# Block down projection as fp32r split products, and a tile of its own for the token numbers

## The edit

The down weights of each expert are now staged and split into an fp32r part and its rest, like gate and up (four more staged pieces of two experts each), so that a row of `expert_weights` has 2304 numbers instead of 1920. The block's hidden values are split as well: ScalarE writes `dA_hi` and `dC`, VectorE subtracts to `dA_lo` and the other half of `dC`. The down projection is five fp32r products per 108 tokens instead of two plain ones. `bhid` has one buffer instead of two. VectorE copies the token numbers to `idx`, the additions read them there, and the load of the next rows waits for the last transpose and for the gates of the earlier block, not for its additions. The order lists of all engines are new (not shown; the same steps, and dAhi, dChi, dAlo, dClo).

```diff
             def block_down(j, n):
                 p = (j.z + n) % 2
-                wait(pe, s_bhm, j.at(3, n + 1))
-                wait(pe, s_bht, j.at(3, n + 1))
+                wait(pe, s_dAlo, j.at(3, n + 1))
+                wait(pe, s_dClo, j.at(3, n + 1))
                 wait(pe, s_y, j.at(3, n))
...
-                w = wb[n][:, :].bitcast(F32)
+                A_hi, C_hi, A_lo, C_lo = (wb[n][:, 1536 + D * k:1536 + D * (k + 1)] for k in range(4))
                 for t in range(4):
                     dst = acc[0:TM, t // 2, D * (t % 2):D * (t % 2 + 1)]
                     tok = slice(TM * t, TM * (t + 1))
-                    mm(dst, bhid[:, p, 0, tok], w[:, 1536:1536 + D], True, False)
-                    last = mm(dst, bhid[:, p, 1, tok], w[:, 1536 + D:WX], False, True)
+                    mm(dst, dA_hi[:, p, tok], A_hi, True, False)
+                    mm(dst, dA_hi[:, p, tok], A_lo, False, False)
+                    mm(dst, dA_lo[:, p, tok], A_hi, False, False)
+                    mm(dst, dC[:, p, tok], C_hi, False, False)
+                    last = mm(dst, dC[:, p, tok], C_lo, False, True)
                 last.then_inc(s_bdown, 1)
...
+            def hidden_hi(j, n, part):
+                p = (j.z + n) % 2
+                wait(act, s_bdown, j.at(3, n - 1))
+                if part == 0:
+                    wait(act, s_bhm, j.at(3, n + 1))
+                    act.activation(dA_hi[:, p, :], bhid[:, 0, :], ACT.Copy).then_inc(s_dAhi, 1)
+                else:
+                    wait(act, s_bht, j.at(3, n + 1))
+                    act.activation(dC[R:P, p, :], bhid[R:P, 1, :], ACT.Copy).then_inc(s_dChi, 1)
...
+            def hidden_lo(j, n, part):
                 p = (j.z + n) % 2
+                if part == 0:
+                    split_lo(dA_lo[:, p, :], bhid[:, 0, :], dA_hi[:, p, :], s_dAhi, j.at(3, n + 1), s_dAlo)
+                else:
+                    split_lo(dC[0:R, p, :], bhid[R:P, 1, :], dC[R:P, p, :], s_dChi, j.at(3, n + 1), s_dClo)
...
 (load_rows)
-                           (s_add, j.at(192, 64 * n - 128)))
+                           (s_job["bTC"], j.at(3, n - 2)), (s_bgk, j.at(3, n - 2)))
...
 (add_block)
-                    pool.indirect_dma_start(out_rows, bass.IndirectOffsetOnAxis(ap=rows[n][0:TM, t, ROW - 1:ROW].bitcast(U32), axis=0),
+                    pool.indirect_dma_start(out_rows, bass.IndirectOffsetOnAxis(ap=idx[0:TM, j.z, n, t:t + 1], axis=0),
                                             y[0:TM, p, t, :], None, compute_op=ALU.add).then_inc(s_add, 16)
...
 (block_gates)
+                wait(dve, s_add, j.at(192, 64 * (n + 1) - 384))
+                dve.tensor_copy(idx[0:TM, j.z, n, :], r[:, :, ROW - 1].bitcast(U32))
```

More of the change, by code:

```diff
@@ L21 @@
 PE_ORDER = (
[10 rows of a table removed]
[10 rows of a table added]
 )
 DVE_ORDER = (
[10 rows of a table removed]
[11 rows of a table added]
 )
 ACT_ORDER = (
[8 rows of a table removed]
[8 rows of a table added]
 )
 POOL_ORDER = (
-    "scat:0@-1 badd:2@-5 addy:0:0@0 addy:0:1@0 rstd:0@1 addy:1:0@0 addy:1:1@0 scat:1@-1 scanin@0 "
-    "badd:0@-4 tscat@-1 rstdf:0@0 rstd:1@1 rstdf:1@0 badd:1@-4 "
+    "badd:1@-5 addy:0:0@0 addy:0:1@0 badd:2@-5 addy:1:0@0 addy:1:1@0 rstd:0@1 scat:0@-1 scanin@0 "
+    "rstd:1@1 scat:1@-1 tscat@-1 rstdf:0@0 badd:0@-4 rstdf:1@0 "
 )
 SP_ORDER = (
[4 rows of a table removed]
[4 rows of a table added]
 )
 HI_ORDER = (
-    "norm:0@0 mixAhi:0@0 inev:0:0@0 inev:0:0@0 yzev:1:1@0 normf:0@0 inev:0:1@1 yzev:1:0@1 norm:0@2 "
-    "normf:0@1 silu:0@1 yzev:0:1@2 "
+    "norm:0@0 norm:0@0 csilu:0:0@0 inev:1:0@0 yzev:1:1@0 exp1@0 mlpChi:0@0 inev:1:0@1 yzev:0:1@1 "
+    "silu:3@0 dsev@1 exp1@1 mlpChi:0@1 inev:1:0@2 yzev:0:1@2 silu:3@1 "
 )
@@ L71 @@
 BLOCK_OPS = ("tbl", "rows", "wts", "bTA", "bTC", "bAhi", "bChi", "bAlo", "bClo", "bgate", "bup", "btail", "bsm", "bst", "bhm", "bht",
-             "bdown", "bgk", "ysc", "badd")
+             "dAhi", "dChi", "dAlo", "dClo", "bdown", "bgk", "ysc", "badd")
 class Index:
@@ L135, in build @@
     CAP = TOK + BLK
-    WX = 1920
+    WX = 2304
     LAST_FULL = 3 * NG
@@ L239, in build @@
         xC = sb("xC", [P, 2, BLK], F32R)
-        bhid = sb("bhid", [P, 2, 2, BLK])
+        bhid = sb("bhid", [P, 2, BLK])
+        dA_hi = sb("dA_hi", [P, 2, BLK], F32R)
+        dA_lo = sb("dA_lo", [P, 2, BLK], F32R)
+        dC = sb("dC", [P, 2, BLK], F32R)
         y = sb("y", [P, 2, 4, D])
         gk = sb("gk", [P, 2, 2, 4])
+        idx = sb("idx", [P, 2, 3, 4], U32)
         tb = sb("tb", [1, 2, 12], U32)
@@ L249, in build @@
         y_flat = y[:, :, :, :].rearrange("p a j d -> p (a j d)")
-        bhid_flat = bhid[:, :, :, :].rearrange("p a t l -> p (a t l)")
+        bhid_flat = bhid[:, :, :].rearrange("p t l -> p (t l)")
         stage = [y_flat[:, 0:4 * D], y_flat[:, 4 * D:8 * D], bhid_flat[:, 0:4 * D]]
@@ L294, in build @@
         s_wx = [sem(f"expert_weights_stored{k}") for k in range(3)]
-        s_wxd = sem("expert_down_stored")
         s_init = sem("table_and_dummy_rows_stored")
@@ L334, in build @@
             "block_gate", "block_up", "block_tail", "block_silu", "block_tail_silu", "block_hidden", "block_tail_hidden", "block_down"))
+        s_dAhi, s_dAlo, s_dChi, s_dClo = (sem(n) for n in ("hiddenA_hi", "hiddenA_lo", "hiddenC_hi", "hiddenC_lo"))
         s_bgc, s_bgk, s_y = sem("block_gate_chain"), sem("block_gates"), sem("block_scaled")
@@ L341, in build @@
         FOLD_COUNT, SMALL_COUNT = 25, 21
-        PIECES = 4 + NE
-        PIECE_AT = [(1, 1), (1, 4), (1, 7), (1, 10)] + [(2, 3), (2, 8), (2, 13), (2, 18), (3, 2), (3, 7), (3, 12), (3, 17)]
-        WXD = 3
+        PIECES = 4 + NE + NE // 2
+        PIECE_AT = [(1, 1), (1, 4), (1, 7), (1, 10)] + [(q, c) for q in (2, 3) for c in (1, 4, 7, 11, 14, 18)]
         block = ctx.enter_context(nc.Block())
@@ L422, in piece_loaded, with pieces_stored @@
             return sum(per[m] for m in range(n % 3, n + 1, 3))
+        def pieces_stored(n):
+            return sum(16 if m < 4 + NE else 32 for m in range(4 + (n - 4) % 3, n, 3))
         def piece_at(n):
@@ L484, in load_weights @@
                 if j.m is None and j.c == 0 and n == 0:
-                    sp.wait_ge(s_wxd, 16 * WXD)
-                    for k in range(3):
-                        sp.wait_ge(s_wx[k], 16 * len(range(k, NE, 3)))
+                    for m in range(PIECES, PIECES + 3):
+                        sp.wait_ge(s_wx[(m - 4) % 3], pieces_stored(m))
                 wait_first(sp, (s_tb[j.z], j.half(32, 32)), (s_bdown, j.at(3, n - 2)))
@@ L506, in load_piece @@
                 e = n - 4
+                if e >= NE:
+                    for k in range(2):
+                        w = w_down[2 * (e - NE) + k]
+                        sp.dma_start(dst[:, 2 * D * k:2 * D * k + D], w[0:P, :]).then_inc(done, 16)
+                        sp.dma_start(dst[:, 2 * D * k + D:2 * D * (k + 1)], both_halves(w[P:D, :])).then_inc(done, 16)
+                    return
                 for k, w in enumerate((w_gate, w_up)):
@@ L510, in load_piece, with store_expert @@
                                  ).then_inc(done, 16)
[L512 to L521, removed]
+            def store_expert(n):
+                sp.wait_ge(s_stage_hi, n + 1)
+                sp.wait_ge(s_stage_lo, n + 1)
+                e, k = n - 4, (n - 4) % 3
+                if e < NE:
+                    sp.dma_start(wx[P * e:P * (e + 1), 0:1536], wb[k][:, 0:1536].bitcast(F32)).then_inc(s_wx[k], 16)
+                    return
+                for m in range(2):
+                    at = 2 * (e - NE) + m
+                    parts = wb[k][:, 0:1536].rearrange("p (s m c) -> p s m c", s=2, m=2)[:, :, m, :]
+                    sp.dma_start(wx[P * at:P * (at + 1), 1536:WX].rearrange("p (s c) -> p s c", s=2), parts.bitcast(F32)).then_inc(s_wx[k], 16)
             def store_constants():
@@ L528, in store_constants @@
                     sp.dma_start(xs[at:at + BLK, :].rearrange("(p j) d -> p j d", j=4), rows[k][0:TM, :, :]).then_inc(s_init, 16)
-                store_down()
             def next_weights(k):
@@ L534, in next_weights @@
                 if k >= 4:
-                    store_expert(k - 4)
+                    store_expert(k)
             def load_tail_table(first, count, at, done):
@@ L544, in tail_rows_load @@
                 if t >= TAIL_ROWS:
-                    sp.wait_ge(s_add, 64 * (LAST_FULL + t - TAIL_ROWS + 1))
+                    sp.wait_ge(s_job["bTC"], LAST_FULL + t - TAIL_ROWS + 1)
+                    sp.wait_ge(s_bgk, LAST_FULL + t - TAIL_ROWS + 1)
                 elif k < 4:
@@ L554, in tail_rows_load @@
                 else:
-                    sp.wait_ge(s_add, 64 * (LAST_FULL - 2 + k - 9))
+                    sp.wait_ge(s_job["bTC"], LAST_FULL - 2 + k - 9)
+                    sp.wait_ge(s_bgk, LAST_FULL - 2 + k - 9)
                 at = sp.value_load(tbt[0:1, 4 * t:4 * t + 1], min_val=0, max_val=NE * CAP)
@@ L572, in first_tail_loads @@
```

(53 more changed lines are left out.)

## The program it belongs to

```python
probs = softmax(x @ router_w)                       # 8 experts, two taken per token
g = silu(einsum('bsd,edh->bseh', x, w_gate))        # D = H = 192
u = einsum('bsd,edh->bseh', x, w_up)
expert_out = einsum('bseh,ehd->bsed', g * u, w_down)
routed = einsum('bse,bsed->bsd', dense_g, expert_out)
shared = (silu(x @ ws_gate) * (x @ ws_up)) @ ws_down
return alpha * shared + (1.0 - alpha) * routed
```

## The kernel as it stood

| | |
|---|---|
| time, median of three | 2638.87 us |
| profiled execution, its own time | 2640.28 us |
| its span | 2638.5 us |
| TensorE matmul busy | 2407.6 us (91%) |
| VectorE busy | 2028.0 us (77%) |
| ScalarE busy | 1291.9 us (49%) |
| GpSimd busy | 1402.6 us (53%) |
| moved by DMA | 402.46 MB, 153 GB/s |

### Profiler output for the unedited kernel

One profiled execution on the slowest core, in us unless ns is written; L12 is line 12 of the kernel. 1 busy time (PEld: TensorE's weight loads), 2 busy tenths in 40 slices (PEclk: granted clock), 3 DMA queues, 4 the chain that ended last, 5 costly groups with the idle time before them and its releaser, 6 DMA issues.

```text
span 2638.5 us, 49996 instructions
## 1 busy us (share of the span) xinstructions
PE 2407.6 (91%) x15479; PEld 2295.4 (87%) x15479; DVE 2028.0 (77%) x7041; ACT 1291.9 (49%) x3176; POOL 1402.6 (53%) x1471
## 2 busy tenths in 40 slices
PE   3478989999999999999999999999999999997773
PEld 2368989999999999999999999999999999996773
DVE  3588987888888888888888888888888888763221
ACT  0355554555555555555555555455555555542331
POOL 1133335555565566655555556556655555565565
PEclk9979999999999999999999999999999999998886
DMA  4454355656555566666566655566655556445761
GB/s 125 144 167 164 121 159 140 163 168 166 157 150 156 155 165 170 172 171 160 159 162 168 171 158 154 144 156 160 172 163 158 160 165 164 96 104 138 192 152 31
DMA packets 347366, 402.46 MB, mean 153 GB/s; under 512 B 58729, under 2 KB 311226, under 8 KB 346974
## 3 DMA queue, kind: packets, MB, share of 16 engines
q1 hardware_dynamic: 254308, 331.36, 39.5%
q0 software_dynamic: 86688, 65.95, 16.0%
q10 hardware_dynamic: 6106, 1.96, 0.4%
HBM read 310.35 MB, written 94.54 MB: 153 GB/s over the span
## 4 chain that ended last, share of the span: by engine, by line
PE 39%; POOL 16%; DVE 14%; DMA 10%; issue 10%; SPq 5%; ACT 4%; POOLq 0%; DVEq 0%; ACTq 0%
PE gu L1449 14%; PE misc L1449 11%; PE acc L1449 11%; POOL out_dram L742 7%; POOL expert_rows L727 4%; DMA rows<-expert_rows 4%; SPq L447 3%; DMA out_dram<-y,rows 3%; DVE pooled L1071 3%; POOL out_dram L779 2%; POOL h L713 2%; DMA ring<-in_x_dram 2%; PE misc L1555 1%; PE misc L1477 1%; ACT L940 1%
## 5 line engine op out<-in xcount | busy, mean ns | idle before, releaser
L742 POOL DMA_INDIRECT out_dram<-y,rows x360 | 583.9, 1622 | 145.5 <-issue 115.7
L727 POOL DMA_INDIRECT expert_rows<-xnf,pos x384 | 397.8, 1036 | 393.9 <-DVE xnf L1215 272.8
L1071 DVE TENSOR_REDUCE pooled<-ring 128x28 f32<-128x448 f32 x672 | 392.5, 611 | 73.7 <-DMA ring<-in_x_dram 70.1
L1449 PE MATMUL acc<-dnw,hid 128*108 128x192 f32 x2304 | 439.9, 328 | 0.0
L704 POOL TENSOR_TENSOR rstd<-rstd,power 108x3 f32<-108x3 f32 x128 | 125.0, 977 | 483.9 <-DVE negm L1089 483.8
L1449 PEld LDWEIGHTS acc<-dnw,hid 128*108 128x108 f32 x2304 | 373.2, 174 | 2.3
L1100 DVE SCALAR_TENSOR_TENSOR conv<-xin,taps,conv 128x324 f32<-128x324 f32 x576 | 317.5, 555 | 18.8 <-ACT conv L883 5.0
L1449 PE MATMUL acc<-wb,bhid 128*108 128x192 f32 x1680 | 301.7, 335 | 11.0 <-ACT y L953 6.6
L1449 PE MATMUL gu<-mlpA_hi,upA_hi 128*128 128x324 f32 x768 | 300.4, 391 | 0.4 <-DVE bhid L1298 0.4
L1449 PEld LDWEIGHTS acc<-wb,bhid 128*108 128x108 f32 x1680 | 281.7, 179 | 15.4 <-issue 13.0
L934 ACT ACTIVATE hid<-gu 128x324 f32<-128x324 f32 x384 | 167.1, 436 | 248.4 <-PE gu L1449 247.6
(11 more groups left out here) (277 smaller groups left out, 5550.0 us busy)
## 6 DMA issues: line engine op xcount, KB each, us to landing
ring<-in_x_dram SPq DMA_DIRECT2D x1344, 112.0 KB
wb<-expert_weights SPq DMA_DIRECT2D x105, 960.0 KB, 8.5
rows<-expert_rows SPq DMA_DIRECT2D x93, 330.8 KB
out_dram<-res SPq DMA_DIRECT2D x64, 243.0 KB
expert_weights<-wb SPq DMA_DIRECT2D x8, 768.0 KB, 7.3
expert_rows<-xnf,pos POOLq DMA_INDIRECT x384
out_dram<-y,rows POOLq DMA_INDIRECT x372
h<-in_txt_dram SPq DMA_DIRECT2D x64, 81.0 KB
```

The costliest lines, as they stand in the source:

```text
L727: pool.indirect_dma_start(xs[:, :], bass.IndirectOffsetOnAxis(ap=pos[0:TM, q.z, b, 3 * r + m:3 * r + m + 1], axis=0), xnf[0:TM, q.z, b, m, ...
L742: pool.indirect_dma_start(out_rows, bass.IndirectOffsetOnAxis(ap=rows[n][0:TM, t, ROW - 1:ROW].bitcast(U32), axis=0), y[0:TM, p, t, :], No ...
L1071: dve.tensor_reduce(pooled[:, tile, 2 * G * j:2 * G * (j + 1)], ring[:, c % RING, :].rearrange("p (t k) -> p t k", k=PATCH), AX_X, ALU.add ...
L1449: return nc.tensor.matmul(dst, w, m, start=start, stop=stop)
```

## A guess before measuring

The prediction took TensorE to bound the loop until VectorE becomes the limit. From 2639 us it took 68 for cheaper products, added 20 for VectorE waits and 5 for staged weights: 2596 us, range 2560 to 2650.

## Measured

The kernel now needs 1.1% less time.

The changed kernel takes 2611.34 us, the median of four runs (2606.83 to 2628.11); the kernel before, beside it, 2640.18 us. The ratio is 0.9886, with a 95% interval of 0.9844 to 0.9928. The profiled execution took 2611.35 us.

What follows compares the result with a forecast made beforehand.

Steps and rivals of the forecast that it cites:

- in the loop TensorE sets the pace: From 600 to 2300 us TensorE, busy 297 of 300 us, is the limit; matmul time saved comes off until VectorE limits.
- 68 us in 90 blocks: Loop's down projections: 20 fp32r products take 2.0 us instead of 2.76, saving 0.75 us a block, 68 us in all.
- Its main rival: Down projection: fp32r below some width streams four times slower, 6.4 us a block, about 3000 us total; chance one in seven.
- VectorE would be busy about 94% of a shorter iteration: In the loop, two more subtractions and a copy add 1.4 us a block, 126 us, raising VectorE from 86%.
- this would cost 20 us: In the loop, VectorE's nearly full in-order queue makes some waits reach TensorE; 20 us taken back from the gain.
- four more staged weight pieces cost the start 5 us: At the kernel's start, the four extra staged weight pieces add about 5 us.
- the early release does little: In the loop, row buffers released early do little, since TensorE hardly waits for rows there.
- the end stays: The last 140 us are paced by additions to the output, not matmuls (TensorE busy 83 of 140), and stay unchanged.

## Review

### Why the prediction held in its number and not in its reasons

The change made the kernel faster, 2640.2 to 2611.3 us, because of the new lists that set the order of every engine's work, taken together with the early release of the row buffers, and not because the down projection became cheaper. The kernel before with the new lists and the early release of the row buffers, and with its old plain fp32 down projection, takes 2593.6 us, 47 us less than before; the early release alone, with the old lists, takes 2646.7 us, a ratio of 1.0024 that holds no gain. The fp32r down projection, put on top, costs 18 us. (The new lists were not run without the release. By difference they are the gain, but whether they would give it without the release is open.)

- The prediction said that in the loop TensorE sets the pace, so that what is taken off a block's products comes off the kernel, 68 us in 90 blocks. This step failed. With plain products put back into the changed kernel, all else equal, it took 2613.3 us, the same time. The size of the term was near: a block's down projection was priced at 2.0 us against 2.76, a saving of 0.75, and by the same measure, from the first start to the end of the last product, it went from 2.76 to 2.06 us, a saving of 0.70. Starts are 0.095 us apart, where 0.10 was said. The section "LDWEIGHTS (loading the stationary operand)" of the page "TensorE: Matmul & The Clock Gate" in the Trainium skill puts a weight load, in ns, at its columns divided by 1.2; for 108 columns that is an estimate of 90 ns. The spacing in the trace agrees, 0.09 to 0.10 us for 16, 32 and for 192 moving columns, though the record of one such weight load lasts 186 ns; that the load sets the spacing is not shown.
- Its main rival, one chance in seven, was that narrow fp32r products stream four times slower, 0.32 us each. They did not: 0.095 us from start to start.
- Where the saving went: TensorE arrives earlier at the transposes of `zs`, the inputs of the scan. They wait for copies on GpSimd, and these stand behind four additions to the output in GpSimd's list. TensorE's wait there rose from 2.2 to 34.3 us in 21 pairs, and after it the granted clock fell for some microseconds in eight of the 21 pairs, 17.0 us of lost clock in 1500 us against 1.7. When the transposes were moved two steps down TensorE's list, with no other list touched, the wait fell to 9.1 us, the lost clock to 3.4, and the kernel to 2587.2 us. So 24 us of what the wait and the clock had taken came back, with ratios to the kernel before of 0.9795 (0.9753 to 0.9837) against 0.9886 (0.9844 to 0.9928). The section "HAM oscillation — how this bites in real kernels" of the same page of the Trainium skill describes this double payment, a wait and then work at the lower clock; the trace agrees, 3.10 us of waiting were followed by a window of 5 us at a clock of 0.50.
- It said that VectorE would be busy about 94% of a shorter iteration, and that this would cost 20 us. VectorE is busy 1665.7 of 1778.3 us in the loop, 93.7%. Shortening the two new subtractions to 8 columns, which takes some 1 us a block off, gave 2593.7 us, 18 us less with a spread of 25 us, and the intervals overlap (0.9721 to 0.9863 against 0.9844 to 0.9928); in the profiled run the loop was only 5.5 us shorter. What the splitting costs as a whole is clearer: the changed kernel with plain products took 2613.3 us, and the same lists and products without any splitting of hidden values and down weights 2593.6. So the price of 20 us was near. It shows as TensorE's wait for `zs`, 7.9 us against 0.9 in 1500 us, and as clock, 6.8 us lost against none. How much of that comes from VectorE's load is open.
- It said that four more staged weight pieces cost the start 5 us. The start, up to the fifth store of the table, was 18.6 us shorter; with the new lists and the old number of pieces it was 14.9 us shorter. The pieces cost nothing that shows.
- It said that the early release does little: with the old lists it does, 1.0024. It said that the end stays: it was 5.6 us longer.
- It left the new lists out of the sum, as if the same steps in another order had the same time. That is the gap: with the early release they took the loop from 71.77 to 70.42 us a pair with the same products, 34 us in 25 pairs, and the start was 15 us shorter. TensorE's idle time in the 25 pairs went from 22.7 us to 0.9. The other 12 us are busy time of the same products; which step's new place gave them is open.

So 2596 us was near 2611 by luck, because two errors met: 68 us of gain from products that gave none in this order, and some 47 us of gain from lists and release that were not counted.

With the transposes moved, the fp32r down projection is at 2587.2 us against 2593.6 without it; the intervals of the two ratios overlap (0.9753 to 0.9837 and 0.9776 to 0.9826), so whether it pays at all is open. What holds that loop at 70.2 us, when TensorE is idle 25 of 1755 us and VectorE is busy 94.8%, was not tried.

### What to carry to other kernels

When engines walk fixed lists, cheaper work on an engine that is busy 99%, as TensorE was here, may still give nothing back: look one wait further, at what it will meet when it comes there earlier, and whose list that stands in. A diff that re-orders the work is two changes; run the new order with the old arithmetic before giving the arithmetic the credit. To fill a wait, try first to move the waiting step later on the engine that waits, which gave 24 us here; moving the work that stood before the late step on the other engine shifted the wait twice, once at a cost of 14 us and once of 178 us.

### What the hardware did that was not expected

- fp32r products with 192 moving columns and 108 stationary ones start 0.095 us apart, as those with 32 or 16 do; plain fp32 with the same shape takes two records, 0.16 us apart. No penalty for the narrower product was seen.
- VectorE's `sel<-pick,rb` (108x48, two inputs in SBUF) took 0.22 us on average before and 0.70 us after (600 to 2100 us), up to 2.38 us, with the same operands. At 1220.60 it took 1.42 us, begun while GpSimd was adding to `h` (1220.18, 1.59 us), and at 1291.28 in the next pair 2.05 us, with such an addition at 1291.49. The section "SBUF: two separate sides" of the page "SBUF — State Buffer" in the Trainium skill says that a VectorE operation with two SBUF inputs and a GpSimd operation that reads SBUF exclude each other on a shared pair of ports, one waiting for the whole of the other. The lengthening here agrees, though no run isolated it.
- In the kernel with short splits the granted clock of a run and its time went together, 0.962 with 2578 us and 0.955 with 2603 us. That TensorE's waits of up to 3.2 us for `zs`, and the lower clock after them, make the difference is likely, and no run here isolates it.
